# Local attention: narrow products for the keys ahead of a tile, q and k turned ahead of the second scores, probabilities copied ahead of the exponentials

**Profile.** The page is one execution under the profiler, slowest core; times in us unless marked ns, Lnnn a source line. Parts: engine busy times, 40 slices in busy tenths (PEclk is TensorE's granted clock), DMA queues, the critical chain, the costliest instruction groups (busy, mean ns, idle before and its releaser), DMA issues. The chain is left out here.

```text
span 3548.7 us, 90762 instructions
## 1 busy us (share of the span) xinstructions
PE 3225.2 (91%) x35624; PEld 2150.7 (61%) x35624; DVE 2721.2 (77%) x5772; ACT 2062.0 (58%) x4223; POOL 1197.0 (34%) x818
## 2 busy tenths in 40 slices
PE   5799999979996999999999999999599998799988
PEld 3356555558885565555555555555377773577763
DVE  4577877645566888988888888889577876677867
ACT  2265656643334666666666666666366765466754
POOL 0100000010001233333333333333488883588860
PEclk8799999979998999999999999999699999899999
DMA  3201010010001333333333333333000000000000
GB/s 108 101 20 27 19 28 19 10 44 0 0 0 45 80 79 79 78 81 80 83 77 77 79 81 79 81 79 76 31 2 1 0 0 31 1 1 1 0 6 24
DMA packets 332076, 151.91 MB, mean 43 GB/s; under 512 B 290611, under 2 KB 304571, under 8 KB 331036
## 3 DMA queue, kind: packets, MB, share of 16 engines
q1 hardware_dynamic: 331724, 147.01, 16.6%
HBM read 35.71 MB, written 10.53 MB: 13 GB/s over the span
## 5 line engine op out<-in xcount | busy, mean ns | idle before, releaser
L1106 DVE CUSTOM_DVE_ANT_0 ps<-ps,a_later 128x1024 f32<-128x1024 f32 x512 | 624.9, 1220 | 160.7 <-PE ps L1017 156.3
L1136 ACT ACTIVATE a_probs<-ps,a_row_min 128x1024 f32<-128x1024 f32 x512 | 569.9, 1113 | 280.5 <-DVE a_row_min L1106 280.4
L1112 DVE STREAM_TRANSPOSE a_probs<-a_probs 128x1024 f32<-128x1024 f32 x512 | 635.2, 1241 | 1.1 <-ACT a_probs L1136 1.1
L1017 PE MATMUL ps<-a_k_part,a_q_part 64*128 64x512 f32 x3072 | 497.8, 428 | 55.9 <-issue 44.0
L1051 PE MATMUL ps<-a_probs,a_v_all 32*64 32x256 f32 x16384 | 522.8, 382 | 0.8 <-ACT a_y_own L1169 0.8
L803 ACT ACTIVATE a_probs_T<-ps 128x512 f32<-128x512 f32 x576 | 312.0, 595 | 231.0 <-PE ps L642 195.2
L1051 PEld LDWEIGHTS ps<-a_probs,a_v_all 32*64 32x64 f32 x16384 | 335.6, 131 | 159.5 <-issue 114.9
L1017 PEld LDWEIGHTS ps<-a_k_part,a_q_part 64*128 64x128 f32 x3072 | 253.9, 186 | 229.9 <-issue 163.8
L999 POOL TENSOR_TENSOR a_y_own<-a_y_own,a_inv_sum 128x1024 f32<-128x1024 f32 x64 | 121.4, 1897 | 715.5 <-ACT a_y_own L1169 715.5
L744 DVE TENSOR_REDUCE a_maxima<-ps 128x1 f32<-128x512 f32 (+3 forms) x512 | 247.0, 503 | 104.6 <-PE ps L614 103.8
L1858 ACT ACTIVATE t_probs<-ps,t_minus_max,t_inv_norm 128x192 f32<-128x192 f32 x512 | 254.7, 507 | 66.6 <-DVE t_minus_max L1946 62.2
(11 more groups left out here) (230 smaller groups left out, 6349.7 us busy)
## 6 DMA issues: line engine op xcount, KB each, us to landing
a_v_all<-a_v_own SPq DMA_DIRECT2D x1024, 64.0 KB, 2.1
a_q_part<-a_q_part SPq DMA_DIRECT2D x256, 128.0 KB, 2.4
qk_dram<-pj_part SPq DMA_DIRECT2D x16, 512.0 KB, 3.7
a_q_rows<-qk_dram SPq DMA_DIRECT2D x192, 32.0 KB
a_k_rows<-qk_dram SPq DMA_DIRECT2D x192, 32.0 KB
mirrored<-bias_dram SPq DMA_DIRECT2D x2, 2048.0 KB
a_w_raw<-in_w_out SPq DMA_DIRECT2D x128, 32.0 KB, 2.2
e_w<-in_w SPq DMA_DIRECT2D x3, 1024.0 KB
```

The costliest lines, as they stand in the source:

```text
L1017: mm = pe.matmul(score_bank(k, c), q_tile(J, of_q, c, w), k_parts[J % 2][of_k][rows, :], start=(m == 0), stop=(m == 2), tile_position=(64 ...
L1106: dve.tensor_tensor_reduce(out=two, in0=two, in1=later[:, at:at + SEQ], scale=1.0, scalar=3e38, op0=ALU.add, op1=ALU.min, accum_out=row_mi ...
L1112: dve.transpose(own, own).then_inc(turned, 1)
L1136: act.activation(probs[J % 2][:, w, :], two, ACT.Exp, bias=row_min[:, slot:slot + 1], scale=-1.0, accum_out=row_sum[:, J % 2, w:w + 1]).th ...
```

**Old kernel.**

| what | value |
|---|---|
| time, median of 3 | 3553.9 us (3550.29 to 3567.01) |
| the profiled execution: time, span | 3550.4 us, 3548.7 us |
| one turn (L1745 starts at 2700.54, 2712.15, 2723.76) | 11.61 us |
| busy in 2600 to 2900 us: PE, DVE, ACT, POOL | 275.01, 240.88, 208.99, 248.08 us |
| granted TensorE clock in that stretch | 1.00 |
| products L1780: median of one | 273 ns |

**Reference program.**

```python
qkv = shift_token(x) @ wqkv                     # q, k, v: 8 heads of 64
q, k = rotary_xpos(l2norm(q) * qs, l2norm(k) * ksc)
# each window of 64 queries looks at its own 64 keys and the 64 before it
sim = einsum('bhwid,bhwjd->bhwij', bq * 8, bk)
sim = where((i < j) | (i > j + WINDOW) | (j == -1), -max, sim)
out = einsum('bhwij,bhwjd->bhwid', softmax(sim), bv)
x = x + out @ wo                                # then a gated MLP on shift_token(x)
```

**Modification.**

- Products: the tile's own keys come first and start the sum over all 128 queries; the keys ahead of the tile, which only its first 64 queries see, are then multiplied for these 64 alone. The transposed probabilities are laid out so that both copies take 192 of each 256 columns.
- TensorE: `front_turn(T+1)` ahead of `scores(b, t, 1)`.
- ScalarE: its copy of the probabilities of 2T-1 ahead of the exponentials of 2T; it also takes over the copy of q from VectorE.
- GpSimd: `remainder(T+3)` goes behind `scale(2T)` and `add_products(T+2)`.

```diff
@@ -1584,6 +1584,9 @@
 
         G = 4
         KEYS = P + LWIN
+
+
+        QUERIES = P + LWIN
         wo, rot, mask, minus_half, minus_row = own.wo[layer], own.rot[layer], own.mask, own.minus_half, own.minus_row
         w_parts = own.w_parts
         h_parts = [[sb(f"h_part{n}{k}", [P, P], F32R) for k in range(2)] for n in range(2)]
@@ -1602,7 +1605,7 @@
         row_sum = sb("row_sum", [P, 2, G])
         inv_sum = sb("inv_sum", [P, 2, G])
         probs = [sb(f"probs{n}", [P, G, 2 * P]) for n in range(2)]
-        probs_T = [sb(f"probs_T{n}", [P, 2, BANK]) for n in range(2)]
+        probs_T = [sb(f"probs_T{n}", [P, 2, 2, 2, P]) for n in range(2)]
         out_T = sb("out_T", [P, 4, P])
 
 
@@ -1709,9 +1712,9 @@
                 def turn(b, t):
                     T = b * TB + t
                     ahead = t + 3
-                    remainder(T + 3, b if ahead < TB else (b + 1) % BATCH, ahead % TB)
                     scale(2 * T, 0)
                     add_products(T + 2)
+                    remainder(T + 3, b if ahead < TB else (b + 1) % BATCH, ahead % TB)
                     scale(2 * T + 1, 1)
                     over_norm(T + 2, t + 2)
 
@@ -1763,8 +1766,8 @@
                         reach(pe, turned5, k)
                         reach(pe, turned6, k)
                     for j in range(G):
-                        for own in range(2):
-                            col = j % 2 * 2 * P + own * P
+                        for own in (1, 0):
+                            col = j % 2 * 2 * P + (1 - own) * P
                             mm = pe.transpose(g.ps[:, 5 + j // 2, col:col + P], probs[s][:, j, own * P:(own + 1) * P], g.ident[:])
                     mm.then_inc(turn_done, 1)
 
@@ -1773,13 +1776,12 @@
                     reach(pe, turned6, k + 1)
                     reach(pe, out_done, k)
                     for pair in range(2):
-                        for own in range(2):
+                        for own, width in ((1, P), (0, LWIN)):
                             for odd in range(2):
                                 h = s * G + 2 * pair + odd
-                                col = odd * 2 * P + own * P
-                                mm = pe.matmul(g.ps[64 * odd:64 * odd + 64, 7, h // 2 * P:(h // 2 + 1) * P],
-                                               v_ring[:, t + own, h * LDH:(h + 1) * LDH], probs_T[s][:, pair, col:col + P],
-                                               start=(own == 0), stop=(own == 1), tile_position=(0, 64 * odd))
+                                mm = pe.matmul(g.ps[64 * odd:64 * odd + 64, 7, h // 2 * P:h // 2 * P + width],
+                                               v_ring[:, t + own, h * LDH:(h + 1) * LDH], probs_T[s][:, pair, odd, 1 - own, 0:width],
+                                               start=(own == 1), stop=(own == 0), tile_position=(0, 64 * odd))
                     mm.then_inc(product_done, 1)
 
                 def project(n):
@@ -1811,8 +1813,8 @@
                         project(T - 2)
                     if exists(b, t, 1):
                         product(2 * T - 2, (t - 1) % TB, 0)
+                    front_turn(T + 1)
                     scores(b, t, 1)
-                    front_turn(T + 1)
                     if exists(b, t, 1):
                         product(2 * T - 1, (t - 1) % TB, 1)
                     turn_probs(2 * T, 0, fronts=T + 2)
@@ -1864,7 +1866,8 @@
                 def evacuate(k, s):
                     reach(act, turn_done, k + 1)
                     reach(act, product_done, k - 1)
-                    act.activation(probs_T[s][:, 1, :], g.ps[:, 6, :], ACT.Copy).then_inc(turned6, 1)
+                    act.activation(probs_T[s][:, 1].rearrange("p h o q -> p h (o q)")[:, :, 0:QUERIES],
+                         g.ps[:, 6, :].rearrange("p (h q) -> p h q", h=2)[:, :, 0:QUERIES], ACT.Copy).then_inc(turned6, 1)
 
                 def take_out(k, s):
                     reach(act, product_done, k + 1)
@@ -1872,8 +1875,8 @@
                        .then_inc(out_done, 1)
 
                 def take_qk(n, t):
-
                     reach(act, front_done, n + 1)
+                    act.activation(flat(q_T[t % 2]), g.ps[:, 5, :], ACT.Copy).then_inc(q_out, 1)
                     t = t % TB + 1
                     act.activation(k_ring[:, :, t * P:(t + 1) * P], g.ps[:, 6, :].rearrange("p (j t) -> p j t", j=4), ACT.Copy)\
                        .then_inc(k_out, 1)
@@ -1882,9 +1885,10 @@
                     T = b * TB + t
                     square(T + 2)
                     take_v(T + 2, t + 2)
+                    if exists(b, t, 1):
+                        evacuate(2 * T - 1, 1)
                     exps(2 * T, t, 0)
                     if exists(b, t, 1):
-                        evacuate(2 * T - 1, 1)
                         take_out(2 * T - 2, 0)
                     ahead = t + 3
                     round_up(T + 3, b if ahead < TB else (b + 1) % BATCH, ahead % TB)
@@ -1953,11 +1957,8 @@
                 def evacuate(k, s):
                     reach(dve, turn_done, k + 1)
                     reach(dve, product_done, k - 1)
-                    dve.tensor_copy(probs_T[s][:, 0, :], g.ps[:, 5, :]).then_inc(turned5, 1)
-
-                def take_q(n, t):
-                    reach(dve, front_done, n + 1)
-                    dve.tensor_copy(flat(q_T[t % 2]), g.ps[:, 5, :]).then_inc(q_out, 1)
+                    dve.tensor_copy(probs_T[s][:, 0].rearrange("p h o q -> p h (o q)")[:, :, 0:QUERIES],
+                         g.ps[:, 5, :].rearrange("p (h q) -> p h q", h=2)[:, :, 0:QUERIES]).then_inc(turned5, 1)
 
                 def add(n, b, t):
                     reach(dve, proj_done, n + 1)
@@ -1979,7 +1980,6 @@
                     rotate(T + 2, t + 2, 1)
                     maxima(2 * T + 1, t, 1)
                     shift(2 * T + 1, t, 1)
-                    take_q(T + 1, t + 1)
                     sum_squares(T + 2)
                     floor_norm(T + 2)
                     invert_sum(2 * T + 1, 1)
@@ -1994,7 +1994,6 @@
                 rotate(1, 1, 1)
                 sum_squares(1)
                 floor_norm(1)
-                take_q(0, 0)
                 batches(dve, turn)
                 last = BATCH * TB - 1
                 add(last - 1, BATCH - 1, TB - 2)
```

**Forecast.** The prediction took two lengthened dependency rings in local attention, 12.0 and 12.1 us, to bound the kernel: a turn of about 12.07 us adds 0.46 x 64 = 29 us, giving 3583 us, 8 times in 10 between 3545 and 3612 us.

**Outcome.** The edit cost 1.1% of the run time.

The changed kernel takes 3598.7 us (3594.4 to 3602.5), the kernel before 3552.1 us. The ratio on record is 1.0113, 95% interval 1.0089 to 1.0136; the two medians divided give 1.0131, which lies in it. The time lies in the range that was forecast, and it is slower, as forecast; the loss of 46.6 us is more than the forecast 29.

What follows compares the result with a forecast made beforehand.

Steps and rivals of the forecast that it cites:

- two waits of TensorE: Local attention: TensorE waits 0.81 us before the second scores and once more before the last transposes; both removed if nothing else bound.
- two rings of dependencies: Local attention: chains through the remainder of h (12.0 us a turn) and through the normed keys (12.1 us), both lengthened.
- The second ring: First scores, exponentials, scaling, adding, remainder of h: 9.74 us; then qkv products to the next scores, 2.27: 12.0 us a turn.
- the first ring: Second scores to normed keys 11.23 us, less 0.28 of rotating, plus 0.1 signal and 1.06 of transposes: 12.1 us a turn.
- The savings off the rings: Narrower products and copies, q's copy moved off VectorE, and TensorE's waits; claimed to lie off both longer rings.
- the 1.25 us a turn: TensorE in local attention: 0.6 + 0.45 + about 0.2 us of narrower products, removable if nothing else bound.
- the second shift: VectorE operation between second scores and normed keys, inside the 11.23 us the forecast read from the trace before.
- less sharing of ports with GpSimd: Possible unseen slack in both rings; TensorE stays the limit, near 3475 or 3515 us; faster by over 0.5%: chance 0.18.

**Why the prediction was right, and what it mis-sized.**

**What bounds the kernel after: right.** The forecast said that the change opens two waits of TensorE but lengthens two rings of dependencies, so that TensorE stops being the limit. It did: TensorE's busy time in 300 us fell from 275 to 254 us, and a turn grew from 11.60 to 12.20 us. The main cause of the measured loss is the ring that arises when the q and k transposes, which need the normed keys from GpSimd, stand ahead of the second scores, which are themselves at the head of the chain that ends in the next normed keys: transposes, scores, maxima, shift, exponentials, reciprocal, scaling, pow, keys. In the trace of the changed kernel its steps add up to 12.20 us, the whole turn, with no gap. The forecast had 12.1 us for it. A run that put back only GpSimd's order (the remainder of h ahead of the scaling) shows this ring by itself: the kernel took 3626.3 us, TensorE no longer waited for the remainder, every step kept its length within 0.01 us but the one with the shift, which grew by 0.58 us, and the turn grew from 12.20 to 12.79 us.

**The second ring: right, and it stands just below.** The remainder of h, moved behind the scaling and the adding on GpSimd, was forecast to give a turn of 12.0 us. In a run that took 0.43 us out of the first ring, by keeping the row maxima in PSUM, this second ring took over: the turn was 11.95 us and the time 3577.7 us, with TensorE waiting 1.59 us a turn for the remainder. When in addition both moved orders were put back, the turn fell to 11.54 us. So, with nothing left that holds up VectorE's small operation on these maxima, the two orders together cost 0.41 us a turn in the loop (0.29 us in the written-out part), some 24 us for both layers. The whole times differ by less, 3577.7 and 3570.6 us, since the second of these kernels stopped longer at loop ends, 12.5 against 4.8 us, and had longer first turns in both layers.

**The savings off the rings: right.** The narrow products shortened TensorE's weight loading from 0.85 to 0.75 us and its multiplying from 1.09 to 0.89 us for each group of heads, the copies of the probabilities went from 0.69 to 0.56 us on VectorE and from 0.60 to about 0.50 on ScalarE, and none of it shows in the turn of 12.20 us, which is the sum of the first ring. The copy of q on ScalarE and the early copy of the probabilities did not cost the loss either: both are in the run with a turn of 11.54 us. They lie on the ring that sets that turn, so what they cost or save alone was not measured; and as that ring stands at 11.54 us, only 0.06 below the turn before, the 1.25 us a turn that the forecast counted as removable were not to be had even without its two rings.

**The term that was mis-sized.** The forecast summed the second shift (a VectorE operation on 128 x 4 numbers) as it stood in the trace before, about 0.5 us, and took it for its duration. It is 0.16 us of work, and the rest is a stop until a running GpSimd operation ends. In the kernel before it was held 0.34 us by the scaling (2718.53 to 2720.00; the shift ran from 2719.51 to 2720.01) and got in before the adding. After the change it falls into the adding, and is held 0.43 us on the ring that sets the turn. With one operand of the shift in PSUM the same kernel took 3577.7 instead of 3598.7 us. Of these 21 us, 0.25 us less in each of 48 turns make 12; the two stretches of written-out turns, 3 us shorter in all, and 1.4 us less of stops at loop ends are part of the rest. The kernel before, in which the shift was held too, was not run with this edit, so how much of the 46.6 us of loss is due to the stop is not measured. The forecast named less sharing of ports with GpSimd as a way to a faster kernel; the hold grew instead.

**The rest of the gap between 29 and 46.6 us.** The forecast took the mean of its two rings, 12.07 us, where the longer one, 12.11, decides. In that one the start of the transposes behind the keys took 0.21 us and not 0.1, and the shift with its stop 0.1 us more; the reciprocal came 0.11 us sooner behind the exponentials. That gives 12.20 us, or 0.60 a turn instead of 0.46; that the 12.1 us came so near is in part these differences cancelling. Two stops of TensorE at loop ends of the first layer, 2.4 and 3.8 us, were not in the forecast.

**What the first runs taught.** The expectation that undoing one order would leave the turn at 12.0 or 12.2 us failed: with the transposes put back the kernel took 3635.5 us, with the remainder put back 3626.3 us, with both 3614.8 us, all slower than the change as a whole (3598.7 us). Each moved the adding relative to the shift: in the loop the shift took 1.16 us with the remainder back, and 2.31 to 2.36 us in the two others, as it began just behind the adding's start. With the transposes put back alone a third ring came in as well: the adding on GpSimd waits for the transposes, the moved remainder stands behind the adding, and the qkv products wait for the remainder. Where the shift was not held, in the written-out turns, this ring alone gave 12.42 us against 11.87 with the whole change. In the kernel with both orders back, keeping the row maxima in PSUM brought the time from 3614.8 to 3570.6 us. A comparison that puts one part of a change back is read wrongly if this isn't seen first: the two orders are not independent.

**Open.** Why TensorE stops at some of the loop's ends wasn't isolated: the kernel before and the changed kernel with the remainder put back pass them without a stop, the other changed kernels stop once or twice. The first ring without the second, at an unhindered shift, wasn't run, nor were the narrow products or the two ScalarE copies one at a time.

**What to carry to other kernels.**

Before moving an instruction ahead of a wait, follow what it waits for round the whole software pipeline: an operation whose input is made at the end of the chain that the delayed one starts closes a ring, and the turn can't then be shorter than the sum of the ring, whatever the engines' busy times say. When a tiny VectorE operation has two durations in one trace, lay its end beside the ends of GpSimd's operations; if they coincide, its length is not its own, and a reordering can multiply it (here from 0.16 to 2.4 us). Moving one of its SBUF operands to PSUM was a one-line cure here, and the control without which the whole times of the other experiments could not be read.

**What the runs showed of the hardware that was not expected.**

- A scalar_tensor_tensor of VectorE with two SBUF operands, 0.16 us by itself, took 0.59, 1.16, 2.31, 2.36 and 2.40 us when it began behind a GpSimd tensor_tensor of 2.35 to 2.40 us, and ended within 0.03 us of it. With one operand in PSUM it took 0.16 us at the same place. The Trainium skill's page "SBUF — State Buffer", section "Who interferes with whom", says that a VectorE instruction with two SBUF inputs contends with a GpSimd instruction that reads SBUF, that the contention is an exclusive lock, and that the order of issue decides who blocks. For the adding, the scaling and the multiplication of the keys the traces agree. For the pow, which reads SBUF too, they do not: in the kernel after, all 60 shifts that began while a pow ran took 0.16 to 0.17 us. The measurement decides.
- Who comes first decided within a few hundredths of a microsecond. In the kernels with both operands in SBUF every shift that began 0.03 or 0.04 us ahead of the adding took 0.16 us, and every one that began with it or behind it was held; at 0.01 and 0.02 us ahead both happened.
- The small tensor_scalar from SBUF to SBUF (128 x 16) is held too: 0.17 us alone, 0.58 us before the change, where it ended within 0.03 us of the adding (2708.32 to 2710.69).
- The turn of the same code differs between the written-out part and the loop: 11.40 and 11.60 us before, 11.87 and 12.20 after.
- TensorE's stops at loop ends: up to 4.7 us of idle time at one such place, and 9 more packets on the instruction queue for each stop, 0, 9 or 18 more than the 245 of the kernel before. The Trainium skill's page "Runtime: NRT & Kernel Launch", section "Instruction fetch mechanics", says that a taken branch to a target outside the instruction memory's window makes the engine wait for a fetch of 16 KiB blocks. The extra packets of 16 KB agree with that; that two of the kernels pass the same loop ends without a stop is what no run here explains.
- GpSimd's pow took 2.91 us for 128 x 16 and 1.65 us for 128 x 8.
